# Attention: the max pass runs 44 units ahead of the scores instead of 56

## The edit

One constant: 44 units of a quad's max pass precede its step 0, and 20 follow within its own steps 0 to 4. In `ring_uses` the units of the next quad so begin in step 5 instead of step 2, and the rows uses, which hang on the count of units, move from steps 2 and 10 to steps 5 and 13. The out uses stay in steps 2 and 10. In the last quad the rows use moves from step 2 to step 5.

```diff
 UNITS = 64
-LEAD = UNITS - 8
+LEAD = UNITS - 20
 STEPS = 16
```

## The computation

```python
q, k, v = (split_heads(_binlinear(x, W, b)) for W, b in ((Wq, bq), (Wk, bk), (Wv, bv)))
att = jnp.einsum('bhtd,bhsd->bhts', q, k) * scale
att = jax.nn.softmax(att, axis=-1)
y = jnp.einsum('bhts,bhsd->bhtd', att, v)
...
return _binlinear(y, Wp, bp)
```

## Where the time went without the edit

| what | before |
|---|---|
| median time | 2430.64 us |
| profiled execution: time / span | 2429.81 us / 2426.7 us |
| mean granted TensorE clock | 0.968 |
| TensorE / VectorE / ScalarE busy over the span | 2271.1 / 1804.3 / 1503.4 us |
| VectorE max reductions (L1514), 1024 of them | 655.1 us busy |
| ScalarE exponentials (L1489), 512 of them | 496.1 us busy |
| TensorE, VectorE, ScalarE busy in 1550 to 1560 us | 10.00, 9.96, 7.90 us |
| granted clock, 890 to 900 / 900 to 910 / 910 to 920 us | 0.50 / 0.70 / 1.00 |
| DMA share, 880 to 890 / 890 to 900 us | 1.08 / 0.44 |

### Its profile

How to read it: one execution, slowest core, us unless ns; L and a number is a source line. 1 busy time by engine, 2 the same in 40 slices (tenths; PEclk the granted TensorE clock), 3 DMA queues, 4 the chain that set the end, 5 groups by cost and what they waited for, 6 DMA issues and landing times. The chain is left out here.

```text
span 2426.7 us, 49245 instructions
## 1 busy us (share of the span) xinstructions
PE 2271.1 (94%) x17324; PEld 1079.1 (44%) x17324; DVE 1804.3 (74%) x2550; ACT 1503.4 (62%) x1989; POOL 769.7 (32%) x692
## 2 busy tenths in 40 slices
PE   5999999999998879999999999997999999999996
PEld 2555555555555312222222222223555555555553
DVE  4777677777775579989989899925777677677773
ACT  3566666666665517767767677774666666666663
POOL 3534334344341441113112113004434433433430
PEclk8999999999999859999999999998999999999998
DMA  5221111211210260112112112002111111111111
GB/s 142 45 46 35 44 44 36 47 41 38 44 39 14 67 128 19 40 31 53 35 30 54 34 30 55 3 1 49 43 41 41 39 41 41 42 40 41 40 32 35
DMA packets 156696, 104.53 MB, mean 43 GB/s; under 512 B 105270, under 2 KB 132192, under 8 KB 154272
## 3 DMA queue, kind: packets, MB, share of 16 engines
q1 hardware_dynamic: 122016, 72.32, 13.0%
q0 software_dynamic: 32656, 29.30, 5.2%
q10 hardware_dynamic: 1904, 1.31, 0.2%
HBM read 34.68 MB, written 8.65 MB: 18 GB/s over the span
## 5 line engine op out<-in xcount | busy, mean ns | idle before, releaser
L1514 DVE TENSOR_REDUCE att_neg_half<-psum 128x1 f32<-128x512 f32 x1024 | 655.1, 685 | 33.1 <-PE psum L1415 30.9
L1489 ACT ACTIVATE att_probs<-psum 128x1024 f32<-128x1024 f32 x512 | 496.1, 1021 | 245.4 <-PE psum L1438 243.7
L996 POOL TENSOR_TENSOR f_rot<-f_rot 128x1024 f32<-128x1024 f32 x128 | 302.3, 2362 | 556.9 <-DVE f_rot L874 556.9
L869 DVE TENSOR_TENSOR f_rot<-psum,tab 128x1024 f32<-128x1024 f32 x128 | 156.8, 1225 | 269.5 <-ACT f_sq L716 202.3
L1008 POOL TENSOR_TENSOR f_rot<-f_rot,f_rnorm 128x1024 f32<-128x1024 f32 x128 | 243.6, 1903 | 283.8 <-ACT f_rnorm L733 283.8
L1438 PE MATMUL psum<-Q,K 96*128 96x512 bf16 x1024 | 272.6, 389 | 11.5 <-issue 10.9
L531 PE MATMUL psum<-wqkv,f_hT 128*128 128x512 f32 (+1 forms) x512 | 252.4, 616 | 32.7 <-DMA f_hT<-xs 16.7
L1449 PE MATMUL psum<-att_probs,att_vq 128*9 128x512 f32 x2048 | 272.6, 605 | 0.6 <-ACT att_probs L1489 0.6
L1415 PE MATMUL psum<-Km,Qm 32*128 32x512 bf16 x704 | 167.8, 409 | 13.7 <-DVE psum L1546 11.8
L746 ACT ACTIVATE f_rot<-f_rot 128x1024 f32<-128x1024 f32 x128 | 135.3, 1057 | 70.3 <-DVE f_rot L889 69.8
L874 DVE TENSOR_TENSOR f_rot<-psum,tab 128x512 f32<-128x512 f32 x256 | 163.7, 681 | 0.0
(11 more groups left out here) (149 smaller groups left out, 3733.3 us busy)
## 6 DMA issues: line engine op xcount, KB each, us to landing
f_v_mix<-f_v_cur SPq DMA_DIRECT2D x256, 130.0 KB, 2.3
f_qkT<-f_qkT SPq DMA_DIRECT2D x128, 128.0 KB, 2.2
Q<-qk_parts POOLq DMA_DIRECT2D x16, 576.0 KB, 2.3
K<-qk_parts POOLq DMA_DIRECT2D x48, 192.0 KB, 9.0
f_hT<-xs SPq DMA_DIRECT2D x128, 64.0 KB, 2.1
qk_parts<-prj_parts SPq DMA_DIRECT2D x16, 256.0 KB, 4.7
Qm<-qk_parts POOLq DMA_DIRECT2D x40, 64.0 KB, 2.2
Km<-qk_parts POOLq DMA_DIRECT2D x80, 32.0 KB, 2.4
```

The lines of the kernel that those rows point to most:

```text
L869: nc.vector.tensor_tensor(rot[b][:, :].rearrange("p (q h d) -> p q h d", q=2, h=FH), qk, one, ALU.mult)
L996: nc.gpsimd.tensor_tensor(rot[b][:, :], rot[b][:, :], rot2[b % 2][:, :], ALU.add).then_inc(add_done, 1)
L1489: nc.scalar.activation(probs[u % 2][:, 2 * e:2 * e + 2, :], e_slot(e), ACT.Exp, scale=float(DH) ** -0.5).then_inc(e_done, 1)
L1514: last = nc.vector.tensor_reduce(neg_half[:, q.slot(ahead), row, kc:kc + 1], bank[:, :], AX.X, ALU.max, negate=True)
```

## Expected

The prediction took the main pass as bound by TensorE, with VectorE close behind. Its terms, -7.2 (prologue) + 1.5 (last quad) + 3 (split) = -2.7 us, gave about 2428 us, range 2423.5 to 2433.

## Measured

The edit hardly moved the run time (+0.24%).

The median of 13 runs is 2435.72 us (2429.12 to 2443.92), that of the kernel before in the same runs 2430.64 us (2428.3 to 2437.37). The ratio is 1.0024, 95% interval 1.0014 to 1.0035: slower by 5.8 us (3.4 to 8.5), where 2.7 us less were forecast.

A forecast was written before the change was run, and what follows sets the result against it.

The forecast's parts named there:

- this brings the scores forward by 7.2 us: Prologue: losing 12 max units at VectorE's pace of 0.60 us each starts the scores 7.2 us earlier.
- these four DMAs: Prologue: row DMAs issued from 886.2 us on, at DMA share 1.08, may land last and end it; upward risk, unsized.
- The split of rows and out: Main pass: an out use alone costs 0.6 us, not 0.49 shared; about 0.1 at each of 29 places, 3 us.
- The last quad: Steps 2 to 4 of the last quad get the 12 units back, 2.57 instead of 2.07 us each: 1.5 us more.
- The clock: Start of the scores: if the granted clock leaves 0.50 at the same moment as before, two or three more steps run slow.
- The rival that was named for slower: Main pass: out use alone costs 0.85 us over a plain step, 10 us in all, 2435 us; slower by over 0.2%: 0.12.

## Review

### Why the prediction was wrong

The prediction was 2428 us, 2.7 us less than before, in a range of 2423.5 to 2433; it came out at 2435.72 us, slower by 5.8 us (ratio 1.0024, 1.0014 to 1.0035).

**The main cause, and the step that failed: "this brings the scores forward by 7.2 us".** The prediction took the 12 max units that the prologue (the first quad's max pass, in which no scores run) loses at VectorE's pace of 0.60 us, and counted all of it as won. The prologue did lose them. But its end was no longer the condition that came last. The first scores also need the rows of maxima, which four small DMAs write after 32 units, and these were issued while the DMA share stood at 1.11 to 1.13 from GpSimd's loads of the second and third quad's Q and K stacks. They took 10.6 us from the first issue until the scores could start. In the kernel before, 22 units of work covered that, with an estimated 1.3 us to spare if the rows took as long there (886.22 + 10.6 against 898.15); with 10 units left TensorE stood 5.75 us, and only 1.36 of the 7.2 us arrived. With the loads of the second quad held back until the rows had landed, the rows took 3.9 us, the scores began 26.25 instead of 32.06 us after the first max matmul, and the ratio to the kernel before fell from 1.0024 to 0.9996. The same edit on the kernel before gave 0.9997 and moved its scores by nothing. The prediction did name these four DMAs as a risk, and then left them out of the sum, at nothing. Its own rows were a warning: the DMA share was 1.08 until 890 us and still 0.44 on the average of the next 10 us, while the shortened prologue would have ended at about 891 us.

The Trainium skill, in "DMA: Bandwidth & Descriptors", section "Queues, rings and completion order", says that each DMA engine takes turns between the queues that have work for it, a packet at a time. The trace agrees in so far as the rows, issued by SyncE on a queue of their own, had their packets between those of the loads (from 896 to 902 us) and were through before the loads' traffic ended (903.15 against 905 us), but late by 6.7 us (10.6 - 3.9); no run here shows how the turns were divided.

**The split of rows and out: right mechanism, size too small.** Before, the transposition of the row maxima and that of a finished output half stood in the same step; now each has its own. Forecast were 0.1 us at each of 29 places, two to a quad, 3 us. It is 0.155 us a place (eight steps, half a quad, take 21.93 instead of 21.775 us), 4.5 us. The out use's transposes, alone in a step, wait 0.38 us for VectorE to free the bank of a max unit; sharing the step with the rows use they wait 0.23 us, as the use just ahead of them is then the rows', whose copy on VectorE takes 0.27 us where a max reduction takes 0.69. With rows and out put back into one step, still 44 units ahead, the halves were 21.77 us again and the ratio 1.0009 (0.9997 to 1.0022).

**The last quad: right.** 1.5 us were forecast for three steps that get their four units back; the last two halves grew by 1.79 us (35.34 to 37.13). 0.15 us of it is one more place of the split, in this quad's step 2, which the count of 29 leaves out: with rows and out joined the first of the two grew by 1.64. The second was then 0.25 us shorter than before, with its out use at step 13 instead of 10.

**The clock: named, not in the sum.** TensorE ran at 1.2 GHz (granted 0.50) through the whole prologue in every profile and rose to 2.4 GHz only after the scores began: 7.9 us after them before, 11.9 us after them in the kernel with 44 units. From the first scores to the eviction of the first output half this cost 1.9 us (26.82 to 28.73): the third step, still begun at 1.2 GHz, took 4.28 us where a plain one takes 2.58. The prediction's form of the risk, a rise at the same moment as before, is not what happened: with the loads held back the scores came earlier and so did the rise. The four kernels with 44 units, profiled once each, lie 0.1 to 1.9 us above the kernel before in this stretch. Whether TensorE's pause of 5.75 us delays the rise is open: the two kernels with the pause have 11.9 and 9.1 us, the two without 9.7 and 8.2.

**The sum, put right** from the pair of profiles: -1.4 (prologue) + 1.9 (clock) + 4.5 (split) + 1.8 (last quad) + 0.4 (two halves near the start and one later, longer by more than the split) = 7.2 us. Of the 9.9 us between this and the forecast of -2.7, 5.8 are the prologue, 1.9 the clock and 1.5 the split. The profiled attention itself grew from 748.59 to 752.48 us, 3.9 us; the missing 3.3 us lie in the six halves around three places where TensorE stands still for over 3 us and the granted clock falls to 0.50; they happened to be cheaper in that execution (18.2 us over plain halves, against 21.5). The timed runs, 3.4 to 8.5 us, hold both.

**The rival that was named for slower,** an out use of 0.85 us over a plain step, is not what happened: it cost 0.65. That the 2435 us of this rival are close to the 2435.72 us measured is chance: the rival puts 10 us on the split, where 4.5 were measured, and has neither the 5.8 us lost in the prologue nor the clock's 1.9.

With both costs removed, rows and out in one step and the loads held back, the kernel with 44 units took 2423.27 us, 0.9975 (0.9961 to 0.9989) of the kernel before. That the shorter lead can gain was right; that this change would was not.

### What to carry to other kernels

A shorter prologue only helps down to the next condition of the first step. List all that it waits for, and price a DMA by the traffic it meets there, not by its latency in quiet: here 10.6 us under the loads' traffic and 3.9 us without. A constant that shifts one kind of work along a schedule also splits steps that two kinds used to share; 0.155 us is nothing at one place and 4.5 us at 29. Loads that are needed much later can be issued behind the small transfer that the first step needs; here that was worth 2.8 thousandths where the step waited for the transfer, and nothing where it didn't.

### What the runs showed of the hardware

Four DMAs with 1 KB each, issued within 3 us on a queue of their own, took 10.6 us from first issue to use while the loads of another queue ran (DMA share 1.13 in the first slice of 5 us, then 0.77 and 0.27), and 3.9 us at a share of 0.00. Under the loads their 32 packets passed 3.4 to 9.4 us after the first issue, without them within 3.5 us of it.

A TensorE that the page shows as busy 10.00 of 10 us can be held at 1.2 GHz for over 30 us: in the prologue, with matmuls at VectorE's pace of 0.60 us, the granted clock stayed 0.50, and it rose only 7.3 to 11.9 us after the denser main pass began. The Trainium skill says, in "TensorE: Matmul & The Clock Gate", section "Part 1: The HAM clock gate (the "warmup" mystery)", that the throttled state is the default and that activity releases it, and that the number of slow matmuls at a start varies between runs. The traces agree on the first in so far as the clock stood at 0.50 at the start and rose in the main pass, but in over 30 us of the prologue's matmuls it did not rise. On the second no run here decides, as each kernel was profiled once.

A single profile's attention carries up to 6.7 us of difference in three slow places that no edit here governs, as much as the whole effect of the change. Comparing two profiles by their spans (2426.7 and 2435.8 us) would have misled: 6.4 us of that lie ahead of the attention, in instructions that the change does not touch.
